# Slots of 128 rows in place of 256 in the expert layers of a graph attention and mixture-of-experts kernel

## The chip, the cores and the metric

One core of one Trainium2 chip runs the whole program. The time is device microseconds of one launch. The kernel before took 1604.63 us, the median of three runs between 1601.33 and 1606.82.

## What is computed

4096 tokens of 256 features go through a graph attention layer with 8 heads and a 4096 x 4096 adjacency, then through a mixture of 8 experts (two chosen per token) plus one shared expert, each a two-layer network 256 -> 1024 -> 256 with a relu between. The change is in the second part:

```python
gate_logits = jnp.einsum('sbd,de->sbe', x, Wg) + bg
weights, selected = jax.lax.top_k(gate_logits, K)          # K = 2 of E = 8
weights = jax.nn.softmax(weights.astype(jnp.float32), axis=-1)
...
h = jax.nn.relu(jnp.einsum('sbd,edf->sbef', x, W1) + b1)
y = jnp.einsum('sbef,efd->sbed', h, W2) + b2
out = jnp.einsum('sbe,sbed->sbd', comb, y)
hs = jax.nn.relu(jnp.einsum('sbd,df->sbf', x, Ws1) + bs1)
shared = jnp.einsum('sbf,fd->sbd', hs, Ws2) + bs2
out = out + 1.0 / K * shared
```

## The kernel before, in words

The program has two parts with engine programs written by hand. `gat` computes the attention; in it SyncE also fills the routed rows of `xs_dram` with zeros (26 issues of 384 rows) and turns the expert weights into pairs of half-precision numbers. `ffn` is the part that the change touches.

`ffn` works in **slots** of `SLOT` = 256 rows. A slot goes through one expert. There are 16 shared slots (all tokens in order, through the shared expert E), and 39 routed slots (`MOE_SLOTS`): the 8192 token-expert pairs sorted by expert, each expert's share padded up to whole slots. Tokens and weights are held as a high and a low half, so each product takes three matmuls.

Order of the work: 10 shared slots (`SH_A`), the 39 routed ones (from `SH_A` to `SH_B`), then the last 6 shared ones. The first shared slots run while GpSimd scatters the tokens into their routed places (L851, 64 indirect DMAs); the last ones run while GpSimd gathers the experts' results (L859, 64 more) and VectorE adds them to the tokens (`add_experts`, L1155), 8 groups of 4 tiles.

One slot, by engine:

- TensorE (`slot`, L910 on): first layer, 48 matmuls into `ps_h` (L916); transposes of the next slot's rows `xs` into `ps_t` (L907); second layer, 48 matmuls of 256 columns into `ps_y` (L933), which wait for the previous slot's drain (`y_ok`) and, pair by pair, for the split hidden layer (`conv`). In the routed loop (L945) the expert's number is loaded from `emap` (L946), and the weights' addresses are computed from it by the sequencer, ahead of the matmuls, in instructions that stand at L916 and L933. In the shared loops the addresses are constants.
- ScalarE: relu of each 128 hidden features (L978) into the ring `hf` of four, then the copy of the transposed rows (L966).
- VectorE: `split_hidden` makes high and low halves for each pair (L1038, L1040); then the drain of `ps_y`, in a shared slot onto the tokens (L1118, with the bias at L1112), in a routed slot into `y_sb` (L1129).
- SyncE: `load_slot` (L800) fills the one `xs` buffer after the transposes of the slot before have read it (`t_done`); `store_slot` (L804) writes `y_sb` to `ys_dram`. Both are in one queue, and the order in the routed loop is:

```python
with sp.Fori(SH_A, SH_B - 1) as s:
    sp.wait_ge(S["t_done"], s + 1)
    load_slot(s - SH_A + 1)
    store_slot(s)          # waits for y_ok of slot s
```

Ahead of it SyncE runs the loop of the first shared slots' loads, then waits for the scatter (`sc_done`) and issues the weights of experts 5 to 7 (L817, 6 MB), whose place in SBUF also held the tokens that are scattered, and then the first routed `xs`.

VectorE computes the routing (ranks, slot numbers `emap`, positions `pos_i`) between its part of slot 0's hidden layer and slot 0's drain. `TAIL` says behind which of the last shared slots each group of expert rows is added.

Of the kernel before, what the change touches and what calls it, by code (L numbers as in the profile page):

```python
# [6 lines left out]
F32 = mybir.dt.float32  # L7
# [4 lines left out]
ALU = mybir.AluOpType  # L12
ACT = mybir.ActivationFunctionType
# [3 lines left out]
P = 128  # L17
N = 4096
D = 256
H = 8  # L20
HD = D // H
DC = D // P
NT = N // P
# [18 lines left out]
E = 8  # L42
# [3 lines left out]
EW = 8 * F  # L46
UNITS = 4 * (E + 1)
WB = 3
SLOT = 256
SUB = SLOT // P  # L50
SH_SLOTS = N // SLOT
SH_A = SH_SLOTS * 5 // 8
MOE_SLOTS = (K * N - E) // SLOT + E
SLOTS = SH_SLOTS + MOE_SLOTS
SH_B = SH_A + MOE_SLOTS
N_ROWS = SLOTS * SLOT
XS = 16.0
# [12 lines left out]
def gat(nc, ctx, hext, mv2, x, x_t, adj_t, w_t, w_n, b_w, a, w_all, s_dram, v_dram, d_dram, w16_dram, xs_dram):  # L70
# [59 lines left out]
    zeros = sb("zeros", [P, 2 * D], F16)  # L130
# [3 lines left out]
    h_ps_buf = [acc[q][k] for q in range(2) for k in range(3)][0:5]  # L134
    hm_acc = acc[1][2]

    Z_STEPS = 26
    Z_ROWS = MOE_SLOTS * SLOT // Z_STEPS


    xr = wn_sb[:, :, :]
# [8 lines left out]
    S = {n: sem(n) for n in names}  # L150
# [26 lines left out]
    def _(sp):  # L177
# [31 lines left out]
        for b in range(NB):  # L209
            for h in range(H):  # L210
                g, q = b * H + h, h % 2
                if b and q == 0:
                    pair = (b - 1) * (IT // 2) + h // 2
                    if pair:
                        sp.wait_ge(S["x2_ok"], pair)
                    sp.dma_start(xr, x[pair * 2 * P:(pair + 1) * 2 * P, :].rearrange("(t p) d -> p t d", p=P)).then_inc(xr_in, 16)
                if b < NB - 1:
                    for k in range(2):
                        sp.wait_ge(S["conv_ok"], g * 2 + NPAIR - 1 + k)
                        load_pair(b + 1, 2 * h + k, k)  # L220
                if g == 0:
                    sp.wait_ge(S["vb_ok"], 2)
                    for k in range(2):
                        sp.dma_start(v_dram[k], v_cur[:, k, :, :].rearrange("p t c -> p (t c)")).then_inc(S["v_st"], 16)
                    sp.wait_ge(S["d_out"], 16)
                    sp.wait_ge(S["v_st"], 32)
                    sp.wait_ge(S["z_ok"], 1)
                if g < Z_STEPS:
                    sp.dma_start(xs_dram[g * Z_ROWS:(g + 1) * Z_ROWS, :].rearrange("(r p) c -> p r c", p=P),
                                 zeros[:, :].rearrange("p (o c) -> p o c", o=1).broadcast_to([P, Z_ROWS // P, 2 * D])).then_inc(S["z_out"], 16)  # L230
                if b == 0 and h + 2 < H:
                    sp.wait_ge(S["vb_ok"], h + 3)
                    sp.dma_start(v_dram[h + 2], v16.rearrange("p t c -> p (t c)")).then_inc(S["v_out"], 16)
                if g == H - 1:
                    for u in range(WB):
                        load_unit(u)
                if b:
                    u = (g - H) // 2 * WB
                    for i in ([0], [1, 2])[q]:
                        store_unit(u + i)  # L240
                if g + 2 < NB * H:
                    b2, h2 = (g + 2) // H, (g + 2) % H
                    if b == 0 and h + 2 < H:
                        sp.wait_ge(S["v_out"], 16 * (h + 1))
                    sp.wait_ge(S["pe_done"], g * NG + NG)
                    sp.dma_start(v_cur[:, q, :, :].rearrange("p t c -> p (t c)"), v_dram[h2]).then_inc(v_in[q], 16)
                    sp.dma_start(d_cur[:, q, :, :].rearrange("p a t -> p (a t)"), d_dram[h2]).then_inc(v_in[q], 16)
                    sp.dma_start(s_cur[:, q, :], s_dram[h2:h2 + 1, b2 * BI:(b2 + 1) * BI].broadcast_to([P, BI])).then_inc(sc_in[q], 16)
                if g == (NB - 1) * H + 2:
                    sp.dma_start(x_sb[:, NT - IT:NT, :], x[(NT - IT) * P:N, :].rearrange("(t p) d -> p t d", p=P)).then_inc(x2_in, 16)  # L250
# [445 lines left out]
def ffn(nc, ctx, x2, mv, w_route, b_route, b1_all, b2_all, w16_dram, xs_dram, ys_dram, out_dram):  # L696
# [4 lines left out]
    def sb(name, shape, dt=F32):  # L701
        return ctx.enter_context(nc.sbuf_tensor(name, shape, dt))
# [10 lines left out]
    b2_sb = sb("b2_sb", [P, E + 1, D])  # L713
    hf = sb("hf", [P, FC // 2, SLOT])
    hh = sb("hh", [P, 2, FC, SLOT], F16)
    xs = sb("xs", [P, SUB, 2, D], F16)
    xt = sb("xt", [P, 2, DC, SLOT], F16)
# [10 lines left out]
    def temp(n, dt=F32):  # L728

        a = used[0]  # L730
        used[0] += 2 * n
        assert used[0] <= EW
        return w_sb[:, 5, a:a + 2 * n].bitcast(dt)
# [5 lines left out]
    scr = temp(MOE_SLOTS * E)  # L739
    top, mark, gap = temp(NT), temp(NT), temp(NT)  # L740
    rstd, var, tmp = temp(NT), temp(NT), temp(NT)
    iota_i = temp(MOE_SLOTS, I32)
    iota_f, k256, desc, cnt, ends, ends2 = temp(MOE_SLOTS), temp(16), temp(E), temp(E), temp(E), temp(E)
    bg_sb, wgf = temp(E), temp(DC * E)
    posf = temp(NT)
    xnf = hh[:, :, :, :].rearrange("p l f n -> p (l f n)").bitcast(F32).rearrange("p (k t d) -> p k t d", k=2, d=D)
    xtt = [temp(4 * DC * P // 2).bitcast(F16).rearrange("p (u l c n) -> p u l c n", u=2, l=2, c=DC) for _ in range(2)]
    wg = temp(DC * E)[:, :].bitcast(F16).rearrange("p (l c e) -> p l c e", l=2, e=E)
    ident16 = sb("ident16", [P, P], F16)
# [2 lines left out]
    ps_t = [ps(f"ps_t{k}", [P, 1024], F16) for k in range(2)]  # L752
# [7 lines left out]
    S = {n: sem(n) for n in names}  # L760
# [25 lines left out]
    def _(sp):  # L786
# [15 lines left out]
        def store_slot(s):  # L802
            sp.wait_ge(S["y_ok"], s + 1)
            sp.dma_start(ys_dram[bass.ds((s - SH_A) * SLOT, SLOT), :].rearrange("(u p) d -> p u d", p=P), y_sb[:, :, :]).then_inc(S["y_out"], 16)  # L804

# [3 lines left out]
        for e in range(2, 5):  # L809
            sp.dma_start(w_sb[:, e, :].rearrange("p (u c) -> p u c", u=4), w16_dram[4 * e:4 * e + 4].rearrange("u p l c -> p u (l c)")).then_inc(S["w_in"], 16)  # L810
        with sp.Fori(2, SH_A - 1) as s:
            sp.wait_ge(S["t_done"], s + 1)
# [140 lines left out]
    def _(act):  # L953
# [9 lines left out]
            copy_pair(k)  # L963
        def copy_t(s):
            act.wait_ge(S["t_done"], s + 1)
            nc.scalar.activation(xt[:, :, :, :].rearrange("p l c n -> p (l c n)"), ps_t[0][:, :], ACT.Copy).then_inc(S["xt_ok2"], 1)  # L966

        def slot(s, e, more, first=False):

# [26 lines left out]
    def _(dve):  # L996
        nd = [0]

        def done(ins):
            nd[0] += 1  # L1000
            ins.then_inc(S["vch2"], 1)
            dve.wait_ge(S["vch2"], nd[0])
# [25 lines left out]

        dve.wait_ge(S["cst"], 3)
        done(nc.vector.tensor_copy(iota_f, iota_i))  # L1030
        done(nc.vector.tensor_scalar(k256, iota_f[:, 0:16], float(SLOT), None, ALU.mult))
        done(nc.vector.tensor_scalar(desc, iota_f[:, 0:E], -1.0, float(E), ALU.mult, ALU.add))
        dve.wait_ge(S["g_ps"], NT // 2)

# [35 lines left out]
        a, b = scan0, scan1  # L1070
        d = 1
        while d < NT:
            done(nc.vector.tensor_copy(b[:, 0:d, :], a[:, 0:d, :]))
            done(nc.vector.tensor_tensor(b[:, d:NT, :], a[:, d:NT, :], a[:, 0:NT - d, :], ALU.add))  # L1074
            a, b = b, a
            d *= 2

        sc16 = scr[:, 0:E * 16].rearrange("p (e k) -> p e k", k=16)
        done(nc.vector.tensor_tensor(sc16, a[:, NT - 1, :].rearrange("p (e o) -> p e o", o=1).broadcast_to([P, E, 16]),
                                     k256.rearrange("p (o k) -> p o k", o=1).broadcast_to([P, E, 16]), ALU.is_gt))  # L1080
        done(nc.vector.tensor_reduce(cnt, sc16, AX, ALU.add))
        done(nc.vector.tensor_copy(ends, cnt))
        c0, c1 = ends, ends2
        d = 1
# [73 lines left out]
            last.then_inc(S["fin_ok"], 1)  # L1158


        TAIL = [[0], [1], [2], [3], [4, 5], [6, 7]]
        for i in range(SH_SLOTS - SH_A):
            shared_slot(SH_B + i, (SH_A + i) * SUB, SH_A + i)
            for g in TAIL[i]:
# [49 lines left out]
```

## Time and profile before

| | |
|---|---|
| median of 3 runs | 1604.63 us |
| the profiled execution | 1604.01 us, span 1602.3 us |
| TensorE busy | 1437.8 us (90%), weight loads 1335.0 us (83%) |
| VectorE / ScalarE / GpSimd busy | 1206.0 / 1054.5 / 147.1 us |
| granted TensorE clock, mean | 0.957 |
| attention part | 0 to about 903 us |
| expert part | about 903 to 1602 us |

The profile is of one execution. Its views are the busy time by line, the chain of waits that ended last (followed back from the last instruction), the timeline of each engine, windows of time with busy shares and granted clock, and the DMA issues with their time to landing. PE is TensorE's matmuls, PEld its weight loads, PEldq its sequencer's own instructions, DVE VectorE, ACT ScalarE, POOL GpSimd, SPq SyncE's queue. Register, branch and DMA-issuing instructions are not counted as busy.

### The profile page before, as it was taken

How to read it: one execution, taken by the hardware profiler on the slowest of the kernel's cores; microseconds unless marked ns; L12 is line 12 of the kernel's file. 1: busy time of each engine (PE TensorE's matmuls, PEld its weight loads, DVE VectorE, ACT ScalarE, POOL GpSimd, SP SyncE). 2: the span in 40 equal slices, each digit the busy share in tenths (PEclk: the TensorE clock that was granted, in tenths of full speed). 3: DMA queues.
4: the chain of work that ended last, by engine and by line, in shares of the span. 5: the costliest groups of instructions: out<-in, count | busy, mean ns of one | idle time of the engine just before them, and what ended most of it. 6: DMA issues, size and time to landing. Idle time of an engine off the chain costs nothing. (4 is left out here: it accounts for less than half of the span.)

```text
span 1602.3 us, 54549 instructions
## 1 busy us (share of the span) xinstructions
PE 1437.8 (90%) x22670; PEld 1335.0 (83%) x22671; DVE 1206.0 (75%) x1999; ACT 1054.5 (66%) x1296; POOL 147.1 (9%) x152
## 2 busy tenths in 40 slices
PE   7668999999999999999999179969999999999984
PEld 5568999999999999999999168968888888888873
DVE  5799999899999999998988786534445445445476
ACT  0189999999999999999999143324334334334331
POOL 0000000000000000000000126710000000000275
PEclk9979999999999999999999569989999999999997
DMA  8766465676675766653440393351111111111254
GB/s 303 265 229 242 181 236 191 224 268 227 226 267 202 263 251 214 251 189 129 170 168 32 90 353 130 128 197 40 52 39 52 52 39 52 52 39 52 70 162 148
DMA packets 118519, 259.33 MB, mean 162 GB/s; under 512 B 23441, under 2 KB 73874, under 8 KB 113362
## 3 DMA queue, kind: packets, MB, share of 16 engines
q1 hardware_dynamic: 111664, 239.94, 42.4%
q0 software_dynamic: 6144, 16.79, 3.3%
q8 instruction: 137, 2.24, 0.6%
q10 hardware_dynamic: 546, 0.13, 0.1%
q14 instruction: 28, 0.23, 0.0%
HBM read 191.68 MB, written 65.14 MB: 160 GB/s over the span
## 5 line engine op out<-in xcount | busy, mean ns | idle before, releaser
L324 PE MATMUL acc<-v_cur,masks 128*128 128x132 f16 x8192 | 741.8, 223 | 61.2 <-DVE masks L620 42.3
L324 PEld LDWEIGHTS acc<-v_cur,masks 128*128 128x128 fp8e4 x8192 | 723.7, 98 | 76.4 <-DVE masks L620 53.0
L394 ACT ACTIVATE masks<-s_cur,d_cur 128x1024 fp8e4<-128x1024 f32 x704 | 737.8, 1137 | 1.4 <-PE acc L326 1.3
L978 ACT ACTIVATE hf<-ps_h,b_sb 128x256 f32<-128x256 f32 x440 | 184.4, 470 | 386.9 <-PE ps_h L916 364.6
L326 PE MATMUL acc<-v_cur,x_sb 128*128 128x66 f16 x4096 | 370.2, 195 | 2.2 <-issue 2.2
L326 PE MATMUL acc<-v_cur,masks 128*128 128x66 f16 x4096 | 367.8, 194 | 1.3 <-issue 1.3
L326 PEld LDWEIGHTS acc<-v_cur,x_sb 128*128 128x128 fp8e4 x4096 | 362.7, 99 | 2.1 <-issue 2.0
L326 PEld LDWEIGHTS acc<-v_cur,masks 128*128 128x128 fp8e4 x4096 | 360.4, 98 | 2.4 <-issue 2.3
L933 PE MATMUL ps_y<-w_sb,hh 128*128 (+1 forms) x2640 | 306.5, 278 | 13.2 <-DVE hh L1040 13.2
L933 PEld LDWEIGHTS ps_y<-w_sb,hh 128*128 128x128 f16 x2640 | 260.5, 100 | 47.4 <-DVE hh L1040 7.9
L916 PE MATMUL ps_h<-xt,w_sb 128*128 128x256 f16 x2640 | 298.5, 274 | 1.1 <-ACT xt L966 1.1
L916 PEld LDWEIGHTS ps_h<-xt,w_sb 128*128 (+1 forms) x2640 | 258.6, 98 | 32.2 <-ACT xt L966 1.4
L571 DVE TENSOR_SCALAR masks<-s_cur,d_cur 128x1024 fp8e4<-128x1024 f32 x320 | 234.4, 751 | 0.7 <-PE acc L326 0.2
L620 DVE TENSOR_TENSOR masks<-masks 128x1024 uint32<-128x1024 uint32 x128 | 156.2, 1220 | 20.0 <-ACT masks L394 19.7
L1038 DVE CAST hh<-hf 128x512 f16<-128x512 f32 x220 | 95.3, 433 | 88.3 <-ACT hf L978 87.6
L1040 DVE TENSOR_TENSOR hh<-hf,hh 128x512 f16<-128x512 f32 x220 | 153.0, 696 | 7.6
L620 DVE TENSOR_TENSOR masks<-masks,x_sb 128x1024 uint32<-128x1024 uint32 x128 | 156.1, 1219 | 1.3 <-ACT masks L394 1.1
L1129 DVE SCALAR_TENSOR_TENSOR y_sb<-ps_y,b_sb 128x256 f32<-128x256 f32 x78 | 29.5, 419 | 146.4 <-PE ps_y L933 146.4
L859 POOL DMA_INDIRECT w_sb<-ys_dram,pos_i x64 | 62.4, 975 | 480.4 <-DMA ys_dram<-y_sb 461.2
L837 POOL MEMSET w_sb<- 128x128 f32 x1 | 0.2, 206 | 829.8 <-POOLq L1179 829.8
L851 POOL DMA_INDIRECT xs_dram<-w_sb,pos_i x64 | 64.1, 1002 | 45.1 <-DVEq L1105 25.9
L966 ACT ACTIVATE xt<-ps_t 128x1024 f16<-128x1024 f16 x55 | 56.3, 1023 | 13.7 <-PE ps_t L907 13.7
(170 smaller groups left out, 797.4 us busy)
## 6 DMA issues: line engine op xcount, KB each, us to landing
stage<-adj_t SPq DMA_DIRECT2D x64, 1024.0 KB, 10.2
v_cur<-v_dram SPq DMA_DIRECT2D x30, 1056.0 KB, 4.8
wbuf<-w_all SPq DMA_DIRECT2D x36, 512.0 KB, 5.0
w_dram<-wbuf SPq DMA_DIRECT2D x36, 512.0 KB, 3.3
w_sb<-w_dram SPq DMA_DIRECT2D x9, 2048.0 KB, 12.8
s_cur<-s_dram SPq DMA_DIRECT2D x32, 512.0 KB, 6.2
xs<-xs_dram SPq DMA_DIRECT2D x53, 256.0 KB, 2.7
xs_dram<-zeros SPq DMA_DIRECT2D x26, 384.0 KB, 12.1
```

The costliest lines, as they stand in the source:

```text
L324: nc.tensor.matmul(acc_tile(q, it, 0, VW), m_ring[:, slot, it * P:(it + 1) * P], v_cur[:, q, j, :], start=(j == 0 and it % 3 == 0), stop=F ...
L326: last = nc.tensor.matmul(acc_tile(q, it, 2 * VC, VW), mask[b % 2][:, j, it * P:(it + 1) * P], v_cur[:, q, j, 2 * VC:VW], start=False, sto ...
L394: nc.scalar.activation(m_ring[:, j % (RING * GJ), :], s_cur[:, q, :], ACT.Relu, bias=d_cur[:, q, 1, j:j + 1], scale=STEP, saturate=False). ...
L571: nc.vector.tensor_scalar(m_ring[:, j % (RING * GJ), :], s_cur[:, q, :], d_cur[:, q, 0, j:j + 1], None, ALU.is_gt, saturate=False).then_in ...
L620: nc.vector.tensor_tensor(ms[:, j0:j0 + GJ, :], ms[:, j0:j0 + GJ, :], mk[par][:, n * GJ:(n + 1) * GJ, :], ALU.bitwise_and).then_inc(S["m_r ...
L851: nc.gpsimd.indirect_dma_start(out=xs_dram, out_offset=bass.IndirectOffsetOnAxis(ap=pos_i[:, k, t:t + 1], axis=0), in_=xhl[:, t, :, :].rea ...
L859: nc.gpsimd.indirect_dma_start(out=gbuf[:, i % GBUF, j, k, :], out_offset=None, in_=ys_dram, in_offset=bass.IndirectOffsetOnAxis(ap=pos_i[ ...
L916: last = nc.tensor.matmul(ps_h[f // 2][:, (f % 2) * SLOT:(f % 2 + 1) * SLOT], w1_at(e, c, lw, f), xt[:, lx, c, :], start=(f % 2 == 0 and n ...
L933: last = nc.tensor.matmul(ps_y[:, u * D:(u + 1) * D], hh[:, lh, f, u * P:(u + 1) * P], w2_at(e, f, lw), start=first, stop=(f == FC - 1 and ...
L978: nc.scalar.activation(hf[:, f % 4, :], ps_h[f // 2][:, (f % 2) * SLOT:(f % 2 + 1) * SLOT], ACT.Relu, bias=bias, scale=XS / (XS * WS)).the ...
L1038: nc.vector.tensor_copy(hh[:, 0, 2 * k:2 * k + 2, :], hf[:, 2 * k % 4:2 * k % 4 + 2, :]).then_inc(S["hi_ok"], 1)
L1040: nc.vector.tensor_tensor(hh[:, 1, 2 * k:2 * k + 2, :], hf[:, 2 * k % 4:2 * k % 4 + 2, :], hh[:, 0, 2 * k:2 * k + 2, :], ALU.subtract).the ...
```

## The change

The slot becomes 128 rows: 32 shared slots, 71 routed ones (63 + 8), and the borders `SH_A` and `SH_B` follow (20 and 91). The zero fills become 24 issues. The count of an expert's slots is taken over 32 thresholds in place of 16 (`CNT`). `xnf` gets a buffer of its own, since `hh`, which it shared, is half as large. `TAIL` spreads the 8 additions over 12 shared slots.

```diff
--- before.py
+++ after.py
@@ -46,10 +46,11 @@
 EW = 8 * F
 UNITS = 4 * (E + 1)
 WB = 3
-SLOT = 256
+SLOT = 128
 SUB = SLOT // P
 SH_SLOTS = N // SLOT
 SH_A = SH_SLOTS * 5 // 8
+CNT = N // SLOT
 MOE_SLOTS = (K * N - E) // SLOT + E
 SLOTS = SH_SLOTS + MOE_SLOTS
 SH_B = SH_A + MOE_SLOTS
@@ -134,8 +135,8 @@
     h_ps_buf = [acc[q][k] for q in range(2) for k in range(3)][0:5]
     hm_acc = acc[1][2]
 
-    Z_STEPS = 26
-    Z_ROWS = MOE_SLOTS * SLOT // Z_STEPS
+    Z_STEPS = 24
+    Z_ROWS = 3 * P
 
 
     xr = wn_sb[:, :, :]
@@ -226,8 +227,8 @@
                     sp.wait_ge(S["v_st"], 32)
                     sp.wait_ge(S["z_ok"], 1)
                 if g < Z_STEPS:
-                    sp.dma_start(xs_dram[g * Z_ROWS:(g + 1) * Z_ROWS, :].rearrange("(r p) c -> p r c", p=P),
-                                 zeros[:, :].rearrange("p (o c) -> p o c", o=1).broadcast_to([P, Z_ROWS // P, 2 * D])).then_inc(S["z_out"], 16)
+                    sp.dma_start(xs_dram[g * Z_ROWS:min((g + 1) * Z_ROWS, MOE_SLOTS * SLOT), :].rearrange("(r p) c -> p r c", p=P),
+                                 zeros[:, :].rearrange("p (o c) -> p o c", o=1).broadcast_to([P, min(Z_ROWS, MOE_SLOTS * SLOT - g * Z_ROWS) // P, 2 * D])).then_inc(S["z_out"], 16)
                 if b == 0 and h + 2 < H:
                     sp.wait_ge(S["vb_ok"], h + 3)
                     sp.dma_start(v_dram[h + 2], v16.rearrange("p t c -> p (t c)")).then_inc(S["v_out"], 16)
@@ -740,10 +741,10 @@
     top, mark, gap = temp(NT), temp(NT), temp(NT)
     rstd, var, tmp = temp(NT), temp(NT), temp(NT)
     iota_i = temp(MOE_SLOTS, I32)
-    iota_f, k256, desc, cnt, ends, ends2 = temp(MOE_SLOTS), temp(16), temp(E), temp(E), temp(E), temp(E)
+    iota_f, k256, desc, cnt, ends, ends2 = temp(MOE_SLOTS), temp(CNT), temp(E), temp(E), temp(E), temp(E)
     bg_sb, wgf = temp(E), temp(DC * E)
     posf = temp(NT)
-    xnf = hh[:, :, :, :].rearrange("p l f n -> p (l f n)").bitcast(F32).rearrange("p (k t d) -> p k t d", k=2, d=D)
+    xnf = sb("xnf", [P, 2, 4, D])
     xtt = [temp(4 * DC * P // 2).bitcast(F16).rearrange("p (u l c n) -> p u l c n", u=2, l=2, c=DC) for _ in range(2)]
     wg = temp(DC * E)[:, :].bitcast(F16).rearrange("p (l c e) -> p l c e", l=2, e=E)
     ident16 = sb("ident16", [P, P], F16)
@@ -963,7 +964,7 @@
             copy_pair(k)
         def copy_t(s):
             act.wait_ge(S["t_done"], s + 1)
-            nc.scalar.activation(xt[:, :, :, :].rearrange("p l c n -> p (l c n)"), ps_t[0][:, :], ACT.Copy).then_inc(S["xt_ok2"], 1)
+            nc.scalar.activation(xt[:, :, :, :].rearrange("p l c n -> p (l c n)"), ps_t[0][:, 0:2 * DC * SLOT], ACT.Copy).then_inc(S["xt_ok2"], 1)
 
         def slot(s, e, more, first=False):
 
@@ -1028,7 +1029,7 @@
 
         dve.wait_ge(S["cst"], 3)
         done(nc.vector.tensor_copy(iota_f, iota_i))
-        done(nc.vector.tensor_scalar(k256, iota_f[:, 0:16], float(SLOT), None, ALU.mult))
+        done(nc.vector.tensor_scalar(k256, iota_f[:, 0:CNT], float(SLOT), None, ALU.mult))
         done(nc.vector.tensor_scalar(desc, iota_f[:, 0:E], -1.0, float(E), ALU.mult, ALU.add))
         dve.wait_ge(S["g_ps"], NT // 2)
 
@@ -1075,9 +1076,9 @@
             a, b = b, a
             d *= 2
 
-        sc16 = scr[:, 0:E * 16].rearrange("p (e k) -> p e k", k=16)
-        done(nc.vector.tensor_tensor(sc16, a[:, NT - 1, :].rearrange("p (e o) -> p e o", o=1).broadcast_to([P, E, 16]),
-                                     k256.rearrange("p (o k) -> p o k", o=1).broadcast_to([P, E, 16]), ALU.is_gt))
+        sc16 = scr[:, 0:E * CNT].rearrange("p (e k) -> p e k", k=CNT)
+        done(nc.vector.tensor_tensor(sc16, a[:, NT - 1, :].rearrange("p (e o) -> p e o", o=1).broadcast_to([P, E, CNT]),
+                                     k256.rearrange("p (o k) -> p o k", o=1).broadcast_to([P, E, CNT]), ALU.is_gt))
         done(nc.vector.tensor_reduce(cnt, sc16, AX, ALU.add))
         done(nc.vector.tensor_copy(ends, cnt))
         c0, c1 = ends, ends2
@@ -1158,7 +1159,7 @@
             last.then_inc(S["fin_ok"], 1)
 
 
-        TAIL = [[0], [1], [2], [3], [4, 5], [6, 7]]
+        TAIL = [[0], [], [1], [], [2], [], [3], [], [4], [5], [6], [7]]
         for i in range(SH_SLOTS - SH_A):
             shared_slot(SH_B + i, (SH_A + i) * SUB, SH_A + i)
             for g in TAIL[i]:
```

The order of the instructions shows what a slot is now. First TensorE in the routed loop, from the load of the expert's number (`TENSOR_LOAD`) into the first layer; an `ISA` row at the matmuls' line is a register instruction that computes a weight address. Before:

```order
L945 ISA
L946 TENSOR_LOAD emap
L946 ISA x2
L911 REGISTER_ALU
L916 ISA
L916 MATMUL ps_h<-xt,w_sb 128x256
L916 ISA
L916 MATMUL ps_h<-xt,w_sb 128x256 x3
```

After:

```order
L946 ISA
L947 TENSOR_LOAD emap
L947 ISA x2
L912 REGISTER_ALU
L917 ISA
L917 MATMUL ps_h<-xt,w_sb 128x128
L917 ISA
L917 MATMUL ps_h<-xt,w_sb 128x128 x3
```

The matmuls have half the columns; the register instructions between them stand as they did, 32 in the first layer of a slot and 16 in the second.

Next SyncE, from the loop of the first shared slots' loads (L811, now L812) to the weights of experts 5 to 7 and the first routed `xs`. Before:

```order
L800 DMA xs<-xs_dram 128x2x512
L811 REGISTER_ALU
L811 COMPARE_AND_BRANCH
L817 DMA w_sb<-w_dram 128x4x2048 x3
L800 DMA xs<-xs_dram 128x2x512
```

After:

```order
L801 DMA xs<-xs_dram 128x512
L812 REGISTER_ALU
L812 COMPARE_AND_BRANCH
L818 DMA w_sb<-w_dram 128x4x2048 x3
L801 DMA xs<-xs_dram 128x512
```

The weights still stand behind the whole loop, which now has 17 turns of 128 rows in place of 7 of 256.

Last VectorE behind the routed stage, at the first additions of expert rows (L1155, now L1156). Before:

```order
L1112 TENSOR_TENSOR hext<-hext,b_sb 128x256 x2
L1118 SCALAR_TENSOR_TENSOR hext<-ps_y,hext 128x256 x2
L1155 SCALAR_TENSOR_TENSOR hext<-w_sb,wts,hext 128x256 x8
L1038 CAST hh<-hf 128x512
L1040 TENSOR_TENSOR hh<-hf,hh 128x512
```

After:

```order
L1113 TENSOR_TENSOR hext<-hext,b_sb 128x256
L1119 SCALAR_TENSOR_TENSOR hext<-ps_y,hext 128x256
L1156 SCALAR_TENSOR_TENSOR hext<-w_sb,wts,hext 128x256 x8
L1039 CAST hh<-hf 128x256
L1041 TENSOR_TENSOR hh<-hf,hh 128x256
```

An addition is as large as before and stands between slots of half the size.

## Rows read from the trace of the kernel before

**Rows 1.** Chain of waits, whole program: start us, us, what.

```profile
1053.28 17.05 DMA xs<-xs_dram
...
1071.41 7.52 PE ps_y L933 x48
1078.93 5.24 PE ps_h L916 x48
...
1501.52 5.25 PE ps_y L933 x48
1507.80 3.44 DMA ys_dram<-y_sb
```

**Rows 2.** TensorE's sequencer in one routed slot: min/median/max ns, first to last start.

```profile
L945 PEldq COMPARE_BRANCH  x1: 208/208/208, 1109.8 to 1109.8; - x1
...
L911 PEldq ALU_OP  x1: 36/36/36, 1110.8 to 1110.8; - x1
...
L916 PEldq FUSED_REGOPS  x32: 46/46/46, 1110.9 to 1114.9; - x32
...
L902 PEldq ALU_OP  x1: 36/36/36, 1115.0 to 1115.0; - x1
...
L933 PEldq FUSED_REGOPS  x16: 46/46/46, 1117.0 to 1120.2; - x16
```

**Rows 3.** Timeline and lines of TensorE: transposes, second layer, weight loads.

```profile
1105.97 0.61 PE L907 MATMUL ps_t<-ident,xs 128*128 128x128 f16 x8
1106.41 5.40 PE L933 MATMUL ps_y<-w_sb,hh 128*128 x48
...
L916 PEld LDWEIGHTS ps_h<-xt,w_sb 128*128 128x128 f16 x768 | 75.6, 99 | 10.8 <-ACT xt L966 1.4
```

**Rows 4.** Timeline of all engines over one routed slot: start us, us, engine.

```profile
1300.51 0.38 SPq L800 DMA_DIRECT2D xs<-xs_dram  x1
...
1303.32 0.45 PEld L907 LDWEIGHTS ps_t<-ident,xs 128*128 128x128 f16 x8 [0.19 <-DMA xs<-xs_dram]
...
1303.62 0.84 ACT L978 ACTIVATE hf<-ps_h,b_sb 128x256 f32<-128x256 f32 x2 [0.47 <-PE ps_h L916]
...
1304.96 0.69 DVE L1040 TENSOR_TENSOR hh<-hf,hh 128x512 f16<-128x512 f32 x1
...
1309.02 3.22 PE L916 MATMUL ps_h<-xt,w_sb 128*128 128x256 f16 x28
1309.44 0.76 DVE L1129 SCALAR_TENSOR_TENSOR y_sb<-ps_y,b_sb 128x256 f32<-128x256 f32 x2 [3.79 <-PE ps_y L933]
1310.38 0.39 SPq L804 DMA_DIRECT2D ys_dram<-y_sb  x1
...
1311.52 0.38 SPq L800 DMA_DIRECT2D xs<-xs_dram  x1
```

**Rows 5.** DMA issues: KB each, median us from issue to landing.

```profile
ys_dram<-y_sb SPq DMA_DIRECT2D x37, 256.0 KB, 2.1
xs<-xs_dram SPq DMA_DIRECT2D x37, 256.0 KB, 2.7
...
w_sb<-w_route SPq DMA_DIRECT2D x1, 8.0 KB, 1.6
```

**Rows 6.** Timeline of TensorE and of SyncE's queue ahead of the routed stage.

```profile
969.44 7.08 PE L933 MATMUL ps_y<-w_sb,hh 128*128 128x256 f16 x48 [3.51 <-DVE hh L1040]
...
1051.75 1.47 SPq L817 DMA_DIRECT2D w_sb<-w_dram  x3
```

**Rows 7.** Timeline of TensorE in the attention stage, two waits; granted clock of a window.

```profile
409.54 0.23 PE L324 MATMUL acc<-v_cur,masks 128*128 128x132 f16 x1 [1.93 <-DVE masks L620]
...
606.97 0.23 PE L324 MATMUL acc<-v_cur,masks 128*128 128x132 f16 x1 [1.75 <-DVE masks L620]
...
410.00:414.00 4.00, 4.00 (x59) 0.57 0.55 181
```

**Rows 8.** Timeline of VectorE behind the routed stage: the first addition of expert rows.

```profile
1523.03 3.38 DVE L1155 SCALAR_TENSOR_TENSOR hext<-w_sb,wts,hext 128x256 f32<-128x256 f32 x8 [4.40 <-DMA w_sb<-ys_dram,pos_i]
```

## The prediction

> **What bounds the kernel now.** I read the chain of waits first. From 1078.93 us on it is nothing but TensorE: first-layer matmuls and second-layer matmuls in turn, 5.24 us each, with a few tenths for transposes between, until 1506.77 [rows 1]. That is the routed stage, 39 slots in 427.8 us, 10.97 us a slot. Ahead of it the chain waits 17.05 us for one load of `xs`; behind it stands the last store of `ys_dram`. So a routed slot costs what TensorE's array needs: 96 matmuls of 256 columns at 109 ns and 8 transposes.
>
> The second view is that of TensorE's own sequencer in one routed slot [rows 2], which the chain does not show since it is hidden today. The loop's branch is at 1109.8 and the slot's first register instruction (L911) at 1110.8: 1.0 us. Then 32 register instructions at L916 compute weight addresses from the expert's number, 1110.9 to 1114.9, 129 ns apart, and L902 follows at 1115.0: 4.2 us for the first layer. At 1117.0, behind the transposes, the second layer's 16 begin. The sequencer needs 4.2 us where the array needs 5.24, so it waits for the array. **The count of these instructions does not depend on how many columns a matmul has.**
>
> The third view is one turn of the store and load pair in order of time [rows 4]. The next slot's first layer starts at 1309.02, which is the end of this slot's second layer. VectorE drains at 1309.44, SyncE issues the store at 1310.38 and, after its loop's branch, the load of the slot after next at 1311.52, which lands 2.7 us later [rows 5]. The load of the turn before was issued at 1300.51 and the transposes that need it began at 1303.32, held up by it for 0.19 us: this chain is just as long as a first layer today.
>
> **The change, slot by slot.** The array's work per row stays: matmuls of 128 columns for 256 in the first layer, the second layer's at 256 columns but half as many. Nearest row for a matmul of 128 columns: the 8 transposes start at 1105.97 and the second layer behind them at 1106.41 [rows 3], 55 ns each. So the array needs 48 x 55 ns = 2.65, 4 x 55 ns = 0.22 and 24 x 109 ns = 2.62, together 5.5 us. Routed rows fall from 39 x 256 = 9984 to 71 x 128 = 9088. If the array set the pace, 71 x 5.5 = 391 us would replace 427.8.
>
> The sequencer's path, per slot: 1.0 (branch to L911) + 4.2 (first layer, 32 register instructions, as the order of the changed kernel still shows) + 0.15 (transposes, L929 at once) + second layer 16 + 4 register instructions at about 0.12 = 2.4. Sum 7.75 us, more than the array's 5.5, and paid 71 times in place of 39.
>
> The load's path, per slot, from the end of a second layer: 0.42 to the drain, 0.42 for one drain in place of two, 0.18 to the store's issue, 1.14 to the load's issue, landing, 0.1 to the transposes [rows 4]. A landing of 128 KB is not shown; bounds are 1.6 us (8 KB) and 2.7 us (256 KB), and I take 2.1, which the 256 KB store also needs [rows 5]. That is 4.36 (3.86 to 4.96), then 0.22 + 2.62: 7.2 us a slot (6.7 to 7.8). It just stays inside the sequencer's 7.75.
>
> The split of the hidden layer: today the last pair's second activation pair starts at 1303.62 and its subtraction ends at 1305.65, 2.3 us after the first layer's end at 1303.32 [rows 4]. With half the columns it is between 1.6 and 2.3. In a routed slot the last piece is needed 0.15 + 3 x 0.6 = 2.0 us after the first layer; so it costs 0 to 0.3. I take 0.15 and a slot of **7.9 us**.
>
> Routed stage: 70 x 7.9 + 7.0 (the last one from its first matmul to its last) = 560 us against 427.8: **+132**.
>
> **Ahead of the routed stage.** VectorE's routing arithmetic stands between slot 0 and slot 1 and ends within 1 us of where it does now. TensorE's second layer of slot 1 started at 969.44 [rows 6]; now about 968, but slot 1 is half as large, so more slots are left: slot 2 starts near 972.7, and each shared slot takes 5.58 (no address arithmetic there; the array's 5.5 and a few hundredths). SyncE issues the loads of experts 5 to 7 only when its loop of `xs` loads is through, and the last turn of that loop waits for the transposes of slot 18 (8 before). Today the loop is long through, and the issue at 1051.75 [rows 6] comes from the scatter. Now slot 17 starts at 972.7 + 15 x 5.58 = 1056.4, its transposes for slot 18 end at 1059.3, and the issue moves to 1059.9. From there to the landing of the first routed `xs` it was 1053.28 + 17.05 - 1051.75 = 18.6 us [rows 1, 6], so 1078.5. TensorE has stood idle and comes back at the low clock: 0.4 for transposes and 24 matmuls at up to 213 ns (the same half slot of today, 48 in 7.52 us [rows 1], was partly so), 5.0. The routed stage starts at 1083.9 in place of 1078.93: **+5**. The bounds: were the issue not late, -6; with shared slots of 5.8 us, +8.
>
> **Behind it.** The 12 shared slots and the 8 additions of expert rows share VectorE's order. An addition takes 3.38 us, and the first had to wait until 1523.03, 16.3 us after the routed stage's end, for its gathered rows [rows 8]. Today an addition fits beside a first layer of 5.24 us. Now the first layer is 2.65: split of the hidden layer starts 0.76 + 3.3 = 4.06 us into the slot and the slot ends 3.65 later, 7.7 us for each slot behind an addition. Count: first addition ends at 19.3; slot 92 at the low clock to 25; then 5.6, and three times 7.7 + 5.6, to 70.5; three slots of 7.7 to 93.6; the last drain and addition 4.2; output 3.3: 101.1. Today it is 1602.3 - 1506.77 = 95.5, set by the gathers. **+6**, with 0 (gathers still last) and +11 (low clock in these gaps) as bounds. The new zero fills (24 issues for 26) and the wider tables of 32 and 71 columns are hidden or under 1 us; were they not, they would cost that.
>
> Sum: 132 + 5 + 6 = +143. The profiled execution took 1604.0 (0.6 under the median): **1747 us**. A change within 0.3% (5 us) could not be told from none.
>
> **Rivals.**
> - The sequencer runs ahead, the load alone sets the slot: 7.2 us. For it: it is well ahead today. Against: the register instructions are evenly spaced while the queue has room, which is its own pace. 70 x 7.2 + 5.6 - 427.8 = +82, with front and tail +93: 1697.
> - The array sets the slot after all, because both paths overlap across slots: 71 x 5.55 - 427.8 = -34, with +11: **1581, faster**. It decides for this if a turn of sequencer and of load is under 5.5 us. Against: the load waits for the store's slot in one queue with one `xs` buffer, and even at 1.6 us landing gives 6.7.
> - TensorE's clock falls in each slot. With slots of 7.9 us the array is idle 2.4 us of each, 0.8 at a stretch and the rest in crumbs. In the attention stage a wait of 1.93 us was followed by a lower clock (0.57 from 410 to 414), one of 1.75 was not [rows 7]. A low stretch cost 7.08 - 5.40 = 1.7 us in a second layer [rows 6, 3]; with 0.5 us of slack in the load's path I take 1.1 a slot, +77: 1824; at the most 1.7 a slot, 1866.
> - Weight loads pace the first layer: one lasts 99 ns [rows 3], and if they did not overlap, 48 would make a first layer of 4.75 us in place of 2.65. Against: the transposes carry a weight load each and follow one another at 55 ns [rows 3]. In routed slots 4.2 us are the sequencer's anyway, so +0.55 a slot, 39; 15 shared slots ahead of the weights' issue 2.1 each, 32; 4 behind without an addition 8. 1747 + 79 = 1826. The Trainium skill, "TensorE: Matmul & The Clock Gate", section "Back-to-back issue gap", gives some 81 ns for a sustained stream of weight loads and matmuls of 128 columns. By that figure, as an estimate, the first layer would be 3.9 us, hidden in routed slots, and the kernel would take some 1770. The trace disagrees so far.
>
> **How the numbers follow.** Forecast 0.58, load alone 0.12, array 0.03, clock 0.20, weight loads 0.07. The forecast's own bounds are slots of 7.7 to 8.2: 1733 to 1768. The range of 8 in 10 takes in the load rival and the nearer half of the clock's: 1695 to 1815. Faster 0.03, same 0.01, slower 0.96.
>
> **What would show it.** Right: 71 turns of 7.9 us; in each, first-layer matmuls spread over 4.1 us with 32 register instructions 129 ns apart and TensorE idle ahead of them; no wait for `xs` ahead of the transposes; the issue of experts 5 to 7 at 1060; VectorE's additions followed by TensorE waits behind the routed stage. Load rival: transposes wait for `xs` in every slot. Clock rival: granted clock under 0.95 over the routed stage. Weight loads: shared slots near 6.8 us. It is wrong altogether if routed slots take 5.6 us.

## The result

The changed kernel took 1740.66 us, the median of four runs (1739.12 to 1742.99), the kernel before 1604.29. The ratio is 1.085, with a 95% interval of 1.083 to 1.087: slower by 136 us, where 143 was forecast. The profiled execution of it has a span of 1741.3 us, 139.0 more than that of before; the parts are taken between the same marks of TensorE's timeline in both.

| stretch | before | after | difference | forecast |
|---|---|---|---|---|
| start to the first routed first layer | 1078.8 | 1083.7 | +4.9 | +5 |
| routed stage | 427.8 | 558.4 | +130.6 | +132 |
| first shared first layer behind it to the end | 95.7 | 99.2 | +3.5 | +6 |

The page of the profile after, its own lines on the busy shares, the clock and the costliest group of the change:

```profile
span 1741.3 us, 63668 instructions
...
PE 1513.9 (87%) x24778; PEld 1370.1 (79%) x24779; DVE 1254.9 (72%) x2376; ACT 1127.3 (65%) x1728; POOL 149.0 (9%) x152
...
PEclk9889999999999999999965899999999999999989
...
L917 PE MATMUL ps_h<-xt,w_sb 128*128 128x128 f16 x4944 | 390.7, 223 | 54.9 <-issue 54.2
...
xs<-xs_dram SPq DMA_DIRECT2D x101, 128.0 KB, 2.0
ys_dram<-y_sb SPq DMA_DIRECT2D x71, 128.0 KB, 1.7
```

TensorE is busy for longer and yet no fuller. The reader should not take the 87% for array work: a first layer whose matmuls are handed out one by one counts as busy over its whole length. One routed slot in the timeline of all engines, with the rows that answer to [rows 4]:

```profile
1303.41 0.42 DVE L1130 SCALAR_TENSOR_TENSOR y_sb<-ps_y,b_sb 128x256 f32<-128x256 f32 x1 [1.55 <-PE ps_y L934]
...
1303.94 4.22 PE L917 MATMUL ps_h<-xt,w_sb 128*128 128x128 f16 x48 [0.79 <-issue]
1304.02 0.35 SPq L805 DMA_DIRECT2D ys_dram<-y_sb  x1
1305.06 0.34 SPq L801 DMA_DIRECT2D xs<-xs_dram  x1
...
1308.06 0.39 PE L908 MATMUL ps_t<-ident,xs 128*128 128x128 f16 x4
...
1308.29 2.78 PE L934 MATMUL ps_y<-w_sb,hh 128*128 x24
...
1309.36 0.42 DVE L1041 TENSOR_TENSOR hh<-hf,hh 128x256 f16<-128x256 f32 x1
...
1311.86 1.25 PE L917 MATMUL ps_h<-xt,w_sb 128*128 128x128 f16 x13 [0.79 <-issue]
```

From first layer to first layer it is 7.9 us. The same 48 matmuls take 2.84 us in a shared slot (below) and 4.22 here. The load of `xs`, issued at 1305.06 and landed 2.0 us later, is there a whole microsecond before the transposes. TensorE's sequencer in this slot (the columns of [rows 2]; the window starts with the turn of the loop at 1302.6 and ends with the next one's):

```profile
L946 PEldq COMPARE_BRANCH  x2: 207/208/208, 1302.7 to 1310.6; - x2
...
L912 PEldq ALU_OP  x1: 36/36/36, 1303.7 to 1303.7; - x1
...
L917 PEldq FUSED_REGOPS  x32: 46/46/46, 1303.8 to 1307.8; - x32
...
L903 PEldq ALU_OP  x1: 36/36/36, 1308.0 to 1308.0; - x1
...
L934 PEldq FUSED_REGOPS  x16: 46/46/46, 1308.2 to 1310.4; - x16
```

It never stands still: 1.0 us from the branch to L912, 4.2 to L903, 0.2 to the second layer, 2.4 to the next branch, 7.9 in all (the view rounds its starts to 0.1 us). The waits of the routed stage say the same from the array's side (us in total, times, longest); 69 times TensorE waits for its own issue, and no row has it waiting for `xs`:

```profile
DVE y_sb L1130 <- PE ps_y L934: 107.0, 69, 1.6
PEld ps_h L917 <- issue: 72.5, 69, 1.2
PE ps_h L917 <- issue: 53.5, 69, 0.9
```

The granted clock over the routed stage and behind it (PEclk, the third number from the end: 1.00 and 0.93):

```profile
1083.70:1635.00 551.30, 497.20 (x5322) 404.60 (x5319) 231.56 (x631) 209.03 (x630) 0.00 (x0) 1.00 0.10 33
1635.00:1742.00 107.00, 78.24 (x984) 67.93 (x984) 71.02 (x194) 38.44 (x116) 64.02 (x64) 0.93 0.44 135
```

Ahead of the routed stage, TensorE and SyncE's queue:

```profile
1057.04 2.84 PE L917 MATMUL ps_h<-xt,w_sb 128*128 128x128 f16 x48
1059.72 0.39 PE L908 MATMUL ps_t<-ident,xs 128*128 128x128 f16 x4
...
1060.89 1.48 SPq L818 DMA_DIRECT2D w_sb<-w_dram  x3
1062.57 2.84 PE L917 MATMUL ps_h<-xt,w_sb 128*128 128x128 f16 x48
...
1079.53 0.61 PE L908 MATMUL ps_t<-ident,xs 128*128 128x128 f16 x4 [8.59 <-DMA xs<-xs_dram]
1079.93 3.94 PE L934 MATMUL ps_y<-w_sb,hh 128*128 128x256 f16 x24
1083.70 3.38 PE L917 MATMUL ps_h<-xt,w_sb 128*128 128x128 f16 x48
```

The weights of experts 5 to 7 are issued 9 us later than in [rows 6], and TensorE stands for 8.59 us until the first routed rows are there. Shared slots follow one another at 5.52 us. Behind the routed stage, VectorE's first addition (as [rows 8]), and TensorE's second layers in the slots behind an addition:

```profile
1656.64 3.38 DVE L1156 SCALAR_TENSOR_TENSOR hext<-w_sb,wts,hext 128x256 f32<-128x256 f32 x8 [7.48 <-DMA w_sb<-ys_dram,pos_i]
```

```profile
1660.74 5.30 PE L934 MATMUL ps_y<-w_sb,hh 128*128 128x256 f16 x24 [9.21 <-DVE hh L1041]
...
1676.13 3.10 PE L934 MATMUL ps_y<-w_sb,hh 128*128 128x256 f16 x24 [1.64 <-DVE hh L1041]
```

### The profile page after: what moved, and what is told of

Same layout as the page of the kernel before. It is cut to its first block and busy times, and to the rows that moved or that the text cites. A ratio compares the mean times of both kernels' runs of the same rounds, so it can differ in the third digit from the quotient of the medians.

```text
span 1741.3 us, 63668 instructions
## 1 busy us (share of the span) xinstructions
PE 1513.9 (87%) x24778; PEld 1370.1 (79%) x24779; DVE 1254.9 (72%) x2376; ACT 1127.3 (65%) x1728; POOL 149.0 (9%) x152
## 5 line engine op out<-in xcount | busy, mean ns | idle before, releaser
L979 ACT ACTIVATE hf<-ps_h,b_sb 128x128 f32<-128x128 f32 x824 | 257.4, 363 | 467.1 <-PE ps_h L917 417.8
L917 PE MATMUL ps_h<-xt,w_sb 128*128 128x128 f16 x4944 | 390.7, 223 | 54.9 <-issue 54.2
L917 PEld LDWEIGHTS ps_h<-xt,w_sb 128*128 (+1 forms) x4944 | 327.1, 98 | 127.0 <-issue 73.5
L934 PE MATMUL ps_y<-w_sb,hh 128*128 (+1 forms) x2472 | 293.5, 276 | 29.6 <-DVE hh L1041 29.0
L1039 DVE CAST hh<-hf 128x256 f16<-128x256 f32 x412 | 121.6, 295 | 229.9 <-ACT hf L979 229.4
L934 PEld LDWEIGHTS ps_y<-w_sb,hh 128*128 128x128 f16 x2472 | 231.8, 98 | 66.4 <-DVE hh L1041 30.8
L1041 DVE TENSOR_TENSOR hh<-hf,hh 128x256 f16<-128x256 f32 x412 | 175.3, 426 | 14.1
L967 ACT ACTIVATE xt<-ps_t 128x512 f16<-128x512 f16 x103 | 61.5, 597 | 9.3 <-PE ps_t L908 9.3
```

What stands on the lines that cost most here:

```text
L917: last = nc.tensor.matmul(ps_h[f // 2][:, (f % 2) * SLOT:(f % 2 + 1) * SLOT], w1_at(e, c, lw, f), xt[:, lx, c, :], start=(f % 2 == 0 and n ...
L934: last = nc.tensor.matmul(ps_y[:, u * D:(u + 1) * D], hh[:, lh, f, u * P:(u + 1) * P], w2_at(e, f, lw), start=first, stop=(f == FC - 1 and ...
L979: nc.scalar.activation(hf[:, f % 4, :], ps_h[f // 2][:, (f % 2) * SLOT:(f % 2 + 1) * SLOT], ACT.Relu, bias=bias, scale=XS / (XS * WS)).the ...
L1039: nc.vector.tensor_copy(hh[:, 0, 2 * k:2 * k + 2, :], hf[:, 2 * k % 4:2 * k % 4 + 2, :]).then_inc(S["hi_ok"], 1)
L1041: nc.vector.tensor_tensor(hh[:, 1, 2 * k:2 * k + 2, :], hf[:, 2 * k % 4:2 * k % 4 + 2, :], hh[:, 0, 2 * k:2 * k + 2, :], ALU.subtract).the ...
```

## The experiments

My theory: a routed slot lasts as long as TensorE's sequencer needs for it, 7.9 us, mostly for register instructions whose number does not depend on the slot's rows. The first rival: the chain of store and load in SyncE's queue sets it. Beneath both lies the array with 5.5 us. e1 to e4, e6 and e7 were executed once each, with the kernel before at 1605.54 us (e1 to e4) and 1603.71 (e6, e7) on the same chips; beside e9 and e10 its median was 1603.37, beside e11 and e12 1603.18. e1, e3, e4 and e7 use the weights of the wrong expert, so they show what the address work costs and are no kernels to use.

**e1: no address arithmetic.** From the changed kernel:

```diff
-            slot(s, e, True)
+            slot(s, 0, True)
```

> The changed kernel, but in the routed slots TensorE takes the weights of expert 0 whatever the slot's expert is, so that its sequencer computes no weight addresses (the expert's number is still loaded). Theory (the sequencer's path sets the slot, the load's path stands just inside it): the load of xs becomes the bound, 0.42 + 0.61 + 1.04 + 2.1 to the transposes and 2.84 behind them, 7.0 us a slot in place of 7.88, the kernel at 1741 - 70 x 0.88 = 1679 us. Rival (the load's path alone sets the slot already): no change, 1741. Rival (TensorE's array, weight loads at 128 columns): no change.

Measured: 1676.62 us, slots of 7.0 us. The waits of 300 us of the stage, 43 slots, now read:

```profile
PE ps_t L908 <- DMA xs<-xs_dram: 54.5, 43, 1.4
```

The register instructions were worth 64 us. What then sets the slot is the load path, at 7.0 us within the 6.7 to 7.8 that the prediction gave it: 0.9 us behind the sequencer, so that in the changed kernel it costs nothing.

**e2: no load path.** The store of `y_sb` goes to GpSimd's queue, idle in this stage, so that the next load of `xs` need not wait behind it:

```diff
             load_slot(s - SH_A + 1)
-            store_slot(s)
...
+        with pool.Fori(SH_A, SH_B) as s:
+            pool.wait_ge(S["y_ok"], s + 1)
+            pool.dma_start(ys_dram[bass.ds((s - SH_A) * SLOT, SLOT), :].rearrange("(u p) d -> p u d", p=P), y_sb[:, :, :]).then_inc(S["y_out"], 16)
```

> The changed kernel with the store of y_sb issued by GpSimd in a loop of its own, so that SyncE issues the load of xs as soon as the transposes before have read the buffer, some 5 us earlier. Theory (the sequencer sets the slot): no change, 7.88 us a slot, 1741 us within 3. Rival (the load's path sets it): slots of 5.6 us and 1581 us.

Measured: 1744.01 us, first layers still 7.9 us apart:

```profile
1297.44 4.19 PE L915 MATMUL ps_h<-xt,w_sb 128*128 128x128 f16 x48 [0.75 <-issue]
...
1305.34 4.22 PE L915 MATMUL ps_h<-xt,w_sb 128*128 128x128 f16 x48 [0.80 <-issue]
```

The load of `xs` is issued at 1302.12, 7.3 us ahead of the transposes that need it. The load rival is out for the changed kernel.

**e3: both at once.**

> Both edits: weights of expert 0 in every routed slot and the store on GpSimd. Theory: both paths are gone, the array sets the slot at 5.52 us (2.68 + 0.22 + 2.62) or a little over, as in the shared slots; 1741 - 70 x 2.3 = 1580 us. Rival (weight loads or the split of the hidden layer set 7.9): no change or over 1700.

Measured: 1615.17 us, a miss of 35 us in the forecast of this run: slots of 6.10 us and not 5.5. The timeline of TensorE and VectorE:

```profile
1299.82 2.85 PE L915 MATMUL ps_h<-xt,w_sb 128*128 128x128 f16 x48 [0.41 <-issue]
...
1302.56 1.29 ACT L977 ACTIVATE hf<-ps_h,b_sb 128x128 f32<-128x128 f32 x4 [0.39 <-DVE hh L1039]
...
1304.21 0.42 DVE L1039 TENSOR_TENSOR hh<-hf,hh 128x256 f16<-128x256 f32 x1
...
1305.92 2.85 PE L915 MATMUL ps_h<-xt,w_sb 128*128 128x128 f16 x48 [0.40 <-issue]
```

Two things that had been hidden come in a row. The ring `hf` of four makes ScalarE wait for VectorE, so the last piece of the split hidden layer is ready 4.8 us into the slot, at 1304.63. TensorE's sequencer stands at the wait for that piece, and only then takes the turn of the loop: 1.3 us for the last second-layer matmuls to be handed out, the branch, the load of the expert's number and the way to the first matmul. 4.8 + 1.3 = 6.1.

**e4: address arithmetic in the second layer alone,** with e2's store.

> The store on GpSimd, and expert 0's weights in the first layer only: 32 of the 48 address instructions of a slot are gone, the 16 of the second layer stay (weights of the wrong expert in the first layer). Theory: the paths add up piece by piece on the sequencer. It reaches the second layer with the first split piece at 2.5 us, needs 2.4 for it, and 1.0 for the loop: slots of 5.9 to 6.2 us, 1741 - 70 x 1.8 = 1615 us (1603 to 1624). Rival (only the pause for the expert's number counts, not the count of address instructions): as with all of them, 1741.

Measured: 1648.94 us, slots of 6.6 us; again above what was expected, by 34, and by the same two things, which none of the expectations of e1 to e4 had: the last split piece is ready 4.8 us into the slot, and the last four register instructions of the second layer and the turn of the loop take 1.8 us behind it. Against e3 the 16 register instructions of the second layer cost 0.5 us a slot, though the sequencer spends 2.2 us on them: most lie beside the wait for the hidden layer. The 32 of the first layer are worth 1744.01 - 1648.94 = 95 us (e2 to e4), those of the second, taken away after them, 34 (e4 to e3).

Two more kernels, e5 and e8, were to keep the slot's own expert by a branch in each turn to one of eight bodies with constant addresses. They gave no time, so what such a branch costs is open.

**e6: the weights of experts 5 to 7 issued by GpSimd** right behind its scatters, not by SyncE behind its loop of loads.

```diff
-        sp.wait_ge(S["y_ok"], 3)
-        for e in range(5, E):
-            sp.dma_start(w_sb[:, e, :].rearrange("p (u c) -> p u c", u=4), w16_dram[4 * e:4 * e + 4].rearrange("u p l c -> p u (l c)")).then_inc(S["w_late"], 16)
...
+        pool.wait_ge(S["sc_done"], 16 * 2 * NT)
+        pool.wait_ge(S["y_ok"], 3)
+        for e in range(5, E):
+            pool.dma_start(w_sb[:, e, :].rearrange("p (u c) -> p u c", u=4), w16_dram[4 * e:4 * e + 4].rearrange("u p l c -> p u (l c)")).then_inc(S["w_late"], 16)
```

> The changed kernel with the three weight loads of experts 5 to 7 issued by GpSimd behind its scatters, and not by SyncE behind its loop of xs loads. Theory (they are issued 7 us late, at 1061, because the loop now runs into slot 17): the issue goes back to 1053 or 1054, the routed stage starts 7 us earlier, the kernel takes 1734 us (within 2). Rival (TensorE's shared slots set the start of the routed stage): no change, 1741.

Measured: 1733.82 us, 6.8 less than the changed kernel's median. In its timeline the issue and the first routed first layer:

```profile
1048.66 2.34 POOL L854 DMA_DIRECT2D w_sb<-w_dram  x3 [1.73 <-DMA xs_dram<-w_sb,pos_i]
```

```profile
1073.54 4.18 PE L918 MATMUL ps_h<-xt,w_sb 128*128 128x128 f16 x48 [0.65 <-issue]
```

The routed stage starts 10.2 us earlier, and of these some 4 are an earlier end of the attention part in this execution (see the last section). So the late issue behind the longer loop is shown, at about 6 us. The routed rows no longer hold TensorE up; its shared slots now set the start of the stage. Two of the last three take 7.3 and 6.8 us in place of 5.52, since their `xs` come late while the weights are under way:

```profile
1057.57 0.40 PE L909 MATMUL ps_t<-ident,xs 128*128 128x128 f16 x4 [1.56 <-DMA xs<-xs_dram]
```

**e7: the kernel before, without address arithmetic** (e1's edit on slots of 256 rows).

> The kernel before (slots of 256 rows) with the weights of expert 0 in every routed slot. Theory: at 10.97 us of array work a slot the sequencer's 7.75 us are hidden, so taking most of them away changes nothing: 1604 us within 3. Rival (part of them is paid already): up to 39 x 1 us less, 1565.

Measured: 1601.55 us against 1603.71: in the run-to-run spread; the routed stage takes 427.4 us for 427.8. With 256 columns the arithmetic is hidden.

**e9: a loop per expert.** The slots are sorted by expert, so TensorE's one routed loop can be eight, each with static weight addresses and with bounds that VectorE writes beside `emap`. The whole computation is kept. With e2's store:

```diff
-        with pe.Fori(SH_A, SH_B) as s:
-            e = pe.value_load(emap[0:1, bass.ds(s - SH_A, 1)], min_val=0, max_val=E - 1)
-            slot(s, e, True)
+        for k in range(E):
+            hi = pe.value_load(bnd[0:1, k:k + 1], min_val=SH_A, max_val=SH_B)
+            with pe.If_lt(lo, hi):
+                with pe.Fori(pe.snap(lo, min_val=SH_A, max_val=SH_B - 1), hi) as s:
+                    slot(s, k, True)
+            pe.reg_mov(lo, hi)
```

> The changed kernel with the store on GpSimd, and on TensorE the routed loop cut into eight loops, one for each expert, whose bounds are the slot counts that VectorE has computed anyway. In each loop the weight addresses are constants and no expert's number is loaded. All of the reference is computed. Theory: between the last split piece (4.8 us) and the next first layer stands only a loop's branch (0.45 us, as in the shared slots), which is inside the array's 5.52: slots of 5.55 to 5.7 us, about 1 us for each change of loop, 1741 - 70 x 2.25 + 6 = 1590 us (1580 to 1600), a little faster than the kernel before. Rival (the split of the hidden layer or the stores on GpSimd set the 6.10 us of the slot with expert 0's weights, not the load of the expert's number): 6.1 us a slot, 1617 us.

Measured: 1581.17 us (four runs, 1580.75 to 1584.18), ratio 0.987 to the kernel before (0.985 to 0.988); slots of 5.53 us:

```profile
1210.70 2.84 PE L916 MATMUL ps_h<-xt,w_sb 128*128 128x128 f16 x48
...
1215.08 0.43 DVE L1045 TENSOR_TENSOR hh<-hf,hh 128x256 f16<-128x256 f32 x1
...
1216.23 0.94 PE L916 MATMUL ps_h<-xt,w_sb 128*128 128x128 f16 x14
```

It even beats e3, whose slots still load a number in each turn: the last piece of the hidden layer is as late here (1215.51, 4.8 us into the slot), but the shorter turn of the loop fits behind it, with the next first layer 0.7 us later. The routed stage takes 397.8 us in place of 558.4. So the register instructions, the number's load and the store's place in the queue together are shown to be the loss of the routed stage. What is left is the array's 5.5 us a slot and seven changes of loop, at which the slot takes 6.2 us.

**e10: with e6's edit and a ring `hf` of eight.**

> The kernel of the run with a loop per expert, and besides it the late weights issued by GpSimd and the ring of the hidden layer twice as long. All of the reference is computed. Theory: 7 us ahead of the routed stage, as measured for that edit alone, and up to 0.3 us behind each addition of expert rows: 1590 - 7 - 2 = 1581 us (1570 to 1592), faster than the kernel before by 1.4%. Rival (the early weights collide with the loads of xs, or the gathers at the end take the gain): no less than the run without the two edits.

Measured: 1571.62 us (five runs, 1569.69 to 1572.31), ratio 0.980 (0.979 to 0.982). Against e9 the profiled execution starts the routed stage 8.3 us earlier (0.9 of it is the attention part's) and takes 2.8 us less in it. The two edits were not tried one by one on e9's kernel. The first rival is seen in part: ahead of the stage, as in e6, two shared slots wait 1.55 and 1.70 us for `xs` beside the early weights. One routed slot, 5.52 us, with its last split piece, ready at 1205.94, 4.5 us into the slot; the ring of four is thus 0.3 of the 4.8 us before:

```profile
1201.41 2.84 PE L917 MATMUL ps_h<-xt,w_sb 128*128 128x128 f16 x48
...
1205.51 0.43 DVE L1046 TENSOR_TENSOR hh<-hf,hh 128x256 f16<-128x256 f32 x1
...
1206.93 1.28 PE L917 MATMUL ps_h<-xt,w_sb 128*128 128x128 f16 x20
```

Behind its routed stage TensorE stands for VectorE's first addition, whose gathered rows are not there:

```profile
1483.87 3.38 DVE L1163 SCALAR_TENSOR_TENSOR hext<-w_sb,wts,hext 128x256 f32<-128x256 f32 x8 [9.11 <-DMA w_sb<-ys_dram,pos_i]
```

```profile
1487.97 4.73 PE L934 MATMUL ps_y<-w_sb,hh 128*128 128x256 f16 x24 [10.85 <-DVE hh L1046]
```

**e11: the same edits at 256 rows,** as far as they fit (the ring of eight does not): does the gain belong to the edits or to the small slots?

> The kernel before, slots of 256 rows, with the same three edits that made the changed kernel fast, as far as they fit: TensorE's routed loop cut into one loop per expert with static weight addresses, the store of the expert's output issued by GpSimd, the late weights issued by GpSimd. Theory (at 256 rows TensorE's array sets the slot, 10.97 us, the address work hides behind it and the late weights are not late): 1604 us, within 3 us; slot 10.95 to 11.0. Rival (the edits are worth something by themselves, so that the gain of the 128-row version is theirs and not the slots'): 1590 us or less.

Measured: 1598.75 us (six runs, 1597.25 to 1601.05), ratio 0.997 (0.996 to 0.998), 2 us below the 1601 to 1607 that were expected. The slots are the old 10.9 us, the routed stage takes 428.3 us, the tail 95.6. What I had wrong is the front: the first routed first layer starts at 1073.23, where it was 1078.77, and only 1.9 us of that is the attention part's earlier end:

```profile
1073.23 7.58 PE L916 MATMUL ps_h<-xt,w_sb 128*128 128x256 f16 x48 [10.73 <-issue]
```

The other 3.6 us are only in part a gain. The rows of the first routed slot now land ahead of the weights, so the last shared slot is finished before TensorE stands, and TensorE waits for the weights, which land at 1071.8. But the matmuls at the low clock are now those of the first routed slot (7.58 us for 5.40, granted clock 0.53 from 1073.23 to 1078.00), where before they were the shared slot's (7.73 in the timeline). The second routed slot starts at 1086.34 for 1089.69, 3.4 us earlier with the attention part's 1.9 in it. The routed slots behind it, each at 10.93 where some took up to 11.1, give 1.7 us more.

**e12: the additions one or two slots later,** on e10's kernel:

```diff
-        TAIL = [[0], [], [1], [], [2], [], [3], [], [4], [5], [6], [7]]
+        TAIL = [[], [], [0], [1], [], [2], [3], [], [4], [5], [6], [7]]
```

> The kernel of e10 with the closing additions put one or two shared slots later (first addition behind the third slot in place of the second, one slot more without an addition in the middle). In e10 TensorE waited 10.85 us for VectorE, which stood at the first addition with its gathers not landed. Theory (the tail is TensorE's and VectorE's chain of 12 slots, and that wait is lost): tail 95 to 96 us in place of 99.5, so about 1568 us. Rival (GpSimd's 64 gathers of 1.3 us each and the additions behind them set the end in any order): at most 1 us less, 1571 us or more.

Measured: 1563.24 us (five runs, 1562.27 to 1569.65), ratio 0.976 (0.975 to 0.978): the fastest, 177 us under the changed kernel with the same slots. VectorE's first addition no longer waits (the second still does, 1.81 us), and behind the first TensorE's second layer waits 1.63 us:

```profile
1481.78 3.37 DVE L1163 SCALAR_TENSOR_TENSOR hext<-w_sb,wts,hext 128x256 f32<-128x256 f32 x8
```

```profile
1485.87 2.89 PE L934 MATMUL ps_y<-w_sb,hh 128*128 128x256 f16 x24 [1.63 <-DVE hh L1046]
```

The tail is 1560.6 - 1464.60 = 96.0 us, in e10 1568.1 - 1468.54 = 99.6. The expectation was 95 to 96 for 99.5. The rest of the 8 us between the medians lies ahead of the routed stage, which this edit does not touch. There the profiles differ by 3.8 us: 1.5 is the attention part's end, and 0.9 are shorter waits for `xs` beside the weights (1.53 and 0.85 us for e10's 1.55 and 1.70). For the remainder I have no cause.

## Why the prediction was right

- **The sequencer sets the slot (forecast 7.9 us, chance 0.58): right.** 7.88 us, made of 1.0, 4.2, 0.2 and 2.4 where the prediction had 1.0, 4.2, 0.15 and 2.4. Unrounded these are 7.87 for 7.75: the missing 0.1 was made up by the 0.15 for the hidden layer (below), which did not occur, so the last digit is luck. That the sequencer is it, and the load not, is shown by e1 and e2 together: taking away its work gives 64 us, taking away the store from the queue nothing.
- **The load path is just inside it (7.2 us): right, a little too long.** 7.0 us in e1. The landing of 128 KB was put at 2.1 us and took 2.0.
- **The split of the hidden layer costs 0.15 us a slot: not seen.** The last subtraction ends at 1309.78, and the sequencer's instructions go on at their own pace beside it. It was mis-sized for another case: where the sequencer is fast (e3) it ends 4.8 us into the slot and costs 0.6, by way of the turn of the loop behind it; the ring is 0.3 of the 4.8 (e10). The prediction saw the ring of four in the kernel and never priced it.
- **Array rival (0.03, 1581 us): false here, but the array did set the slot** in e9, at 1581.17 us, once the sequencer's work and the load path were gone. e11 shows that this gain needs the small slots: with the same edits at 256 rows the routed stage takes 428.3 us, in e12 394.9. The estimate of 71 x 5.55 = 394 was of the right size.
- **Clock rival (0.20): false.** The granted clock was 1.00 over the routed stage, with gaps of 0.79 us in front of every first layer. It fell where TensorE stood for long: behind the 9.21 us wait the granted clock was 0.50 from 1660.70 to 1665.50, the lower level (1.2 GHz), and the second layer took 5.30 us, against 2.78.
- **Weight-load rival (0.07): false.** First layers of 128 columns take 48 x 56 ns in shared slots. The Trainium skill, "TensorE: Matmul & The Clock Gate", section "Back-to-back issue gap", gives 81 ns for a sustained stream; this trace's 2.68 us from first layer to transposes for 48 pairs of weight load and matmul does not bear it out.
- **Ahead of the stage (+5): the sum right (+4.9) by luck, its parts not.** 2.0 of it is the attention part's later end in this execution, and forecasts of two parts were too long by about as much. Of the change's own 2.9, the chain is as forecast: issue at 1060.89, which without the 2.0 of the later start is 1058.9 (forecast 1059.9, from shared slots of 5.58 us that took 5.52), and rows there 18.6 us later. The larger mis-sized term is the half slot at the low clock, 4.2 us for a forecast of 5.4.
- **Behind it (+6): +3.5.** The slots behind an addition take 7.65 us (forecast 7.7), and the mechanism holds: TensorE waits 1.64 us for the hidden layer in each. The mis-sized term is the first addition's end, 17.9 us behind the stage and not 19.3; its gathered rows came earlier. (The prediction's own numbers, 16.3 + 3.38, make 19.7.)

## What to carry to other kernels

Halving a tile halves what an engine computes, not what its sequencer does: ahead of such a change, count the instructions per turn that do no array work, take their spacing from the trace, and compare with the new array time. Where an index is sorted, a loop per value with static addresses takes that work away altogether. And a limit that is removed uncovers the next at once: here the sequencer stood 0.9 us above the load path, and that as much above the hidden layer's ring and the loop's turn, so a single edit gives back only a part (e1 64 us, e2 nothing, all together 160), and the worth of one part depends on which were taken away before.

## What the runs showed of the hardware

- Register instructions that compute an address stand about 129 ns apart on TensorE's sequencer beside the matmuls of 128 columns, as beside those of 256 [rows 2], although each shows 46 ns of its own. The matmuls handed out between them are in the 129 ns.
- The turn of a loop with the load of a number from SBUF costs about 1.1 us from the branch to the next matmul (e3: branch at 1304.8, first matmul at 1305.92), 0.3 of it the load itself. In e9, without the load, it is at most 0.56 us (branch at 1215.67, first matmul at 1216.23), and it then hides beside the array's work.
- A DMA of 128 KB landed in 2.0 us (`xs`) and 1.7 (`ys_dram`), one of 256 KB in 2.7 and 2.1 [rows 5]. Half the bytes save 0.4 to 0.7 us; on a line through both sizes, an estimate, some 1.3 us of either would be left at no bytes. These are issues of SyncE. The same store issued by GpSimd landed in 2.0 us (e2, 128 KB) and 2.5 (e11, 256 KB). The Trainium skill, "DMA: Bandwidth & Descriptors", section "Anatomy of one DMA — SWDGE (gpsimd) path", puts the fixed part of a DMA on GpSimd's path at about 2.0 us and adds bytes / 436e9 for the transfer. By that, as an estimate, the stores would take 2.3 and 2.6 us; e2's is 0.3 below it, e11's agrees within 0.1.
- The attention part, the same in all kernels but for its zero fills, ended up to 6 us apart in single executions (expert part from 900 to 906 us). A difference of 2 or 3 us ahead of the expert part in two single profiles is no finding.
